# State-space stage: preparation of the next half-round laid out anew over the sixteen steps, convolution in quarters, three buffers for the scan

### What does this kernel compute?

```python
def _mamba(h, Win, Wconv, bconv, Wx, Wdt, bdt, Alog, Dp, Wout):
    x, z = jnp.split(h @ Win, 2, axis=-1)
    xp = jnp.pad(x, ((0, 0), (D_CONV - 1, 0), (0, 0)))
    x = sum((xp[:, k:k + h.shape[1], :] * Wconv[None, None, :, k] for k in range(D_CONV))) + bconv
    x = jax.nn.silu(x)
    dbc = x @ Wx
    dt = jax.nn.softplus(dbc[..., :DT_RANK] @ Wdt + bdt)
    Bm = dbc[..., DT_RANK:DT_RANK + D_STATE]
    Cm = dbc[..., DT_RANK + D_STATE:]
    dA = jnp.exp(dt[..., None] * -jnp.exp(Alog))
    dBx = dt[..., None] * Bm[:, :, None, :] * x[..., None]
    def step(hc, ins):                       # over positions
        dA_t, dBx_t, C_t = ins
        hc = dA_t * hc + dBx_t
        return (hc, jnp.einsum('bdn,bn->bd', hc, C_t))
    ...
    y = (y + Dp * x) * jax.nn.silu(z)
    return y @ Wout
```

### What was edited?

- The convolution of the next half-round stands as four quarters (two taps for one half of the positions) behind steps 0 to 3, instead of whole behind step 5. The x, B/C, B-parts and dt projections follow behind steps 5 to 7, the z projection moves from step 6, ahead of them, to step 9, behind them.
- In TensorE's program the sums over y of a step stand ahead of the preparation, not behind it. The output projection of the half-round before moves from step 3 to step 12, and its copy on ScalarE from 4 to 13.
- ScalarE follows: silu of x at step 4, silu of z by itself at step 11, the others at 6 to 10. It computes relu in place of identity for dt, so that the sum that ends softplus is a plain addition, and this moves from VectorE (step 12) to GpSimd (step 10).
- GpSimd's other pieces move: the residual of B from 10 to 8, dt·x from 12 to 13, adding the input from 5 to 15.
- Scan result and product with C have three buffers instead of two (`TRIO`), with the waits to match.

```diff
@@ -800,7 +800,7 @@
 
 
     K, M = keep, keep["m"]
-    RING = 4
+    RING, TRIO = 4, 3
     PARTS = 3 * 32
     Q = 2 * B
     ROUND = DS * Q
@@ -816,7 +816,7 @@
         dt, dtx = sb("m_dt", [P, 2, L]), sb("m_dtx", [P, 2, L])
         b_parts = sb("m_bparts", [PARTS, 2, L], bf16)
         c_row, da = sb("m_crow", [P, RING, L]), sb("m_da", [P, RING, L])
-        hs, hc = sb("m_hs", [P, 2, L]), sb("m_hc", [P, 2, L])
+        hs, hc = sb("m_hs", [P, TRIO, L]), sb("m_hc", [P, TRIO, L])
         gated, ob = sb("m_gated", [P, L]), sb("m_ob", [P, L])
         z, y = ps("m_z", [P, L]), ps("m_y", [P, L])
         bb = [ps(f"m_bb{i}", [P, L]) for i in range(2)]
@@ -832,54 +832,54 @@
                     mm = pe.matmul(out[:, halves[h]], lhsT, rhs(h), start=True, stop=True)
                 mm.then_inc(S[sig], 1)
             xs_j = lambda h: xs[:, j, halves[h]]
-            if n == 5:
-                if q:
-                    pe.wait_ge(S["dabs"], q)
-                if q >= 2:
-                    pe.wait_ge(S["ocp"], q - 1)
-                if q < 2:
-                    pe.wait_ge(S["wtap"], DC * (j + 1))
-                for h in range(2):
-                    for s in range(DC):
-                        lo, hi = h * HALF, (h + 1) * HALF
-                        if j == 0:
-                            lo = max(lo, s)
-                        else:
-                            hi = min(hi, L - s)
-                        by = -s if j == 0 else s
-                        mm = pe.matmul(z[:, lo:hi], w_tap[:, j, DC - 1 - s, :], K["h_T"][:, at + lo + by:at + hi + by],
-                                       start=(s == 0), stop=(s == DC - 1), skip_group_check=True)
-                mm.then_inc(S["xmm"], 1)
+            if n < DC:
+                h = n // 2
+                if n == 0:
+                    if q:
+                        pe.wait_ge(S["zcp"], q)
+                    if q >= 3:
+                        pe.wait_ge(S["ocp"], q - 2)
+                    if q < 2:
+                        pe.wait_ge(S["wtap"], DC * (j + 1))
+                for s in range(n % 2 * 2, n % 2 * 2 + 2):
+                    lo, hi = h * HALF, (h + 1) * HALF
+                    if j == 0:
+                        lo = max(lo, s)
+                    else:
+                        hi = min(hi, L - s)
+                    by = -s if j == 0 else s
+                    mm = pe.matmul(z[:, lo:hi], w_tap[:, j, DC - 1 - s, :], K["h_T"][:, at + lo + by:at + hi + by],
+                                   start=(s == 0), stop=(s == DC - 1), skip_group_check=True)
+                if n == DC - 1:
+                    mm.then_inc(S["xmm"], 1)
+            elif n == 5:
+                pe.wait_ge(S["xs"], q + 1)
+                project(z[0:DR + 2 * DS, :], w_x[:, j, :], xs_j, "dbcmm")
             elif n == 6:
-                pe.wait_ge(S["xs"], q + 1)
-                project(z, w_in[:, j, DI:2 * DI], lambda h: K["h_T"][:, at + h * HALF:at + (h + 1) * HALF], "zmm")
-            elif n == 7:
-                pe.wait_ge(S["zcp"], q + 1)
-                project(z[0:DR + 2 * DS, :], w_x[:, j, :], xs_j, "dbcmm")
-            elif n == 8:
                 pe.wait_ge(S["dbccp"], q + 1)
                 project(z[0:PARTS, :], w_b[:, j, :], xs_j, "bmm")
-            elif n == 9:
+            elif n == 7:
                 pe.wait_ge(S["bf"], q + 1)
                 project(z, w_dt[:, j, :], lambda h: dbc[0:DR, halves[h]], "dtmm")
+            elif n == 9:
+                pe.wait_ge(S["dabs"], q + 1)
+                project(z, w_in[:, j, DI:2 * DI], lambda h: K["h_T"][:, at + h * HALF:at + (h + 1) * HALF], "zmm")
 
         def prepare_ac(ac, q, n):
 
             j = q % 2
             rev = slice(None) if j == 0 else slice(None, None, -1)
-            if n == 6:
+            if n == 4:
                 ac.wait_ge(S["xmm"], q + 1)
                 if q >= 2:
-                    ac.wait_ge(S["y2"], q - 1)
+                    ac.wait_ge(S["y1"], q - 1)
                 ac.activation(xs[:, j, rev], z[:, :], ACT.Silu, bias=vec[:, j, 0:1]).then_inc(S["xs"], 1)
-                ac.wait_ge(S["zmm"], q + 1)
-                ac.activation(zs[:, j, rev], z[:, :], ACT.Silu).then_inc(S["zcp"], 1)
-            elif n == 8:
+            elif n == 6:
                 ac.wait_ge(S["dbcmm"], q + 1)
                 if q:
                     ac.wait_ge(S["rowput"], 16 * q)
                 ac.activation(dbc[:, :], z[0:DR + 2 * DS, :], ACT.Copy).then_inc(S["dbccp"], 1)
-            elif n == 9:
+            elif n == 7:
                 ac.wait_ge(S["bmm"], q + 1)
                 if q >= 2:
                     ac.wait_ge(S["bput"], DS * (q - 1))
@@ -887,51 +887,54 @@
                 if q:
                     ac.wait_ge(S["blo"], q)
                 ac.activation(b_res[:, :], z[0:PARTS, :], ACT.Copy).then_inc(S["bf"], 1)
-            elif n == 10:
+            elif n == 8:
                 ac.wait_ge(S["dtmm"], q + 1)
                 if q >= 2:
                     ac.wait_ge(S["dbx"], DS * (q - 1))
-                ac.activation(dt[:, j, :], z[:, :], ACT.Identity, bias=vec[:, j, 1:2]).then_inc(S["dtz"], 1)
+                ac.activation(dt[:, j, :], z[:, :], ACT.Relu, bias=vec[:, j, 1:2]).then_inc(S["dtz"], 1)
                 ac.activation(dtx[:, j, :], z[:, :], ACT.Abs, bias=vec[:, j, 1:2]).then_inc(S["dabs"], 1)
-            elif n == 11:
-
+            elif n == 9:
                 ac.wait_ge(S["dabs"], q + 1)
                 ac.activation(dtx[:, j, :], dtx[:, j, :], ACT.Exp, scale=-1.0).then_inc(S["dexp"], 1)
                 ac.wait_ge(S["dexp"], q + 1)
                 ac.activation(dtx[:, j, :], dtx[:, j, :], ACT.Ln, bias=1.0).then_inc(S["dln"], 1)
+            elif n == 10:
                 ac.wait_ge(S["bres"], q + 1)
                 for g in (1, 2):
                     ac.activation(b_parts[32 * g:32 * g + 32, j, :], b_res[32 * g:32 * g + 32, :], ACT.Copy)\
                       .then_inc(S["bmid"], 1)
-
-        def prepare_ve(ve, q, n):
+            elif n == 11:
+                ac.wait_ge(S["zmm"], q + 1)
+                if q >= 2:
+                    ac.wait_ge(S["y2"], q - 1)
+                ac.activation(zs[:, j, rev], z[:, :], ACT.Silu).then_inc(S["zcp"], 1)
+
+        def prepare_po(po, q, n):
 
             j = q % 2
-            if n == 12:
-                ve.wait_ge(S["dtz"], q + 1)
-                ve.wait_ge(S["dln"], q + 1)
-                ve.scalar_tensor_tensor(dt[:, j, :], dt[:, j, :], 0.0, dtx[:, j, :], ALU.max, ALU.add).then_inc(S["dt"], 1)
-
-        def prepare_po(po, q, n):
-
-            j = q % 2
-            if n == 10:
+            if n == 8:
                 po.wait_ge(S["bf"], q + 1)
                 po.wait_ge(S["bhi"], q + 1)
                 nc.gpsimd.tensor_tensor(b_res[:, :], b_res[:, :], b_parts[:, j, :], ALU.subtract).then_inc(S["bres"], 1)
+            elif n == 10:
+                po.wait_ge(S["dtz"], q + 1)
+                po.wait_ge(S["dln"], q + 1)
+                nc.gpsimd.tensor_tensor(dt[:, j, :], dt[:, j, :], dtx[:, j, :], ALU.add).then_inc(S["dt"], 1)
             elif n == 12:
                 po.wait_ge(S["bmid"], 2 * (q + 1))
+                po.wait_ge(S["dt"], q + 1)
                 if q:
                     po.wait_ge(S["hc"], DS * (q - 1) + n + 1)
                 nc.gpsimd.tensor_tensor(b_parts[64:96, j, :], b_res[64:96, :], b_parts[64:96, j, :], ALU.subtract).then_inc(S["blo"], 1)
                 po.wait_ge(S["blo"], q + 1)
+            elif n == 13:
                 po.wait_ge(S["dt"], q + 1)
                 po.wait_ge(S["xs"], q + 1)
                 nc.gpsimd.tensor_tensor(dtx[:, j, :], dt[:, j, :], xs[:, j, :], ALU.mult).then_inc(S["dtx"], 1)
 
         def prepare_sp(sp, q, n):
 
-            if n == 9:
+            if n == 7:
                 sp.wait_ge(S["dbccp"], q + 1)
                 if q >= 2:
                     sp.wait_ge(S["hc"], DS * (q - 1))
@@ -970,8 +973,10 @@
                 def project_out(q):
 
                     i = q % 2
-                    if q + 1 < Q:
-                        pe.wait_ge(S["dabs"], q + 2)
+                    if q + 2 < Q:
+                        pe.wait_ge(S["zcp"], q + 3)
+                    if q:
+                        pe.wait_ge(S["ocp"], q)
                     pe.wait_ge(S["y2"], q + 1)
                     for h in range(2):
                         mm = pe.matmul(z[DM * i:DM * i + DM, halves[h]], w_out[:, i, :], gated[:, halves[h]], start=True, stop=True)
@@ -984,7 +989,7 @@
                         pe.wait_ge(S["y1"], q)
                     pe.wait_ge(S["hc"], k + 1)
                     for h in range(2):
-                        mm = pe.matmul(y[:, halves[h]], K["ident"][:, :], hc[:, k % 2, halves[h]],
+                        mm = pe.matmul(y[:, halves[h]], K["ident"][:, :], hc[:, k % TRIO, halves[h]],
                                        start=(k % DS == 0), stop=(k % DS == DS - 1))
```

(28 more changed lines are left out.)

### What does the profiler show before the change?

The page is one execution under the profiler, slowest core; times in us unless marked ns, Lnnn a source line. Parts: engine busy times, 40 slices in busy tenths (PEclk is TensorE's granted clock), DMA queues, the critical chain, the costliest instruction groups (busy, mean ns, idle before and its releaser), DMA issues. The chain is left out here.

```text
span 2750.0 us, 37888 instructions
## 1 busy us (share of the span) xinstructions
PE 2215.1 (81%) x13700; PEld 1068.1 (39%) x13700; DVE 1822.1 (66%) x2265; ACT 1508.9 (55%) x2194; POOL 874.8 (32%) x696
## 2 busy tenths in 40 slices
PE   2437888887722999999999996699998688869998
PEld 1312333333200222222222222466655566656666
DVE  3518888888925788888888863866654699950111
ACT  2435444444400677777777775355454599963333
POOL 2206666666730000000000001533322488860000
PEclk8668899989965899999999998899999999989999
DMA  3222333333303021121121002000000300000000
GB/s 108 107 87 102 118 121 120 124 117 123 135 29 102 25 64 52 49 70 42 51 65 49 24 2 76 1 1 2 1 1 1 77 1 1 1 1 5 9 8 12
DMA packets 70973, 143.33 MB, mean 52 GB/s; under 512 B 28129, under 2 KB 37129, under 8 KB 67209
## 3 DMA queue, kind: packets, MB, share of 16 engines
q1 hardware_dynamic: 70792, 140.97, 15.7%
HBM read 122.51 MB, written 17.99 MB: 51 GB/s over the span
## 5 line engine op out<-in xcount | busy, mean ns | idle before, releaser
L680 ACT ACTIVATE b_probs<-b_score 128x512 f32<-128x512 f32 x1056 | 556.5, 603 | 330.1 <-PE b_score L619 316.0
L710 DVE TENSOR_REDUCE b_mpart<-b_small 128x2 f32<-128x1024 f32 x512 | 603.5, 1220 | 194.5 <-PE b_small L595 193.2
L1105 POOL TENSOR_TENSOR m_hc<-m_hs,m_crow 128x1024 f32<-128x1024 f32 x128 | 300.1, 2351 | 179.5 <-PE m_y L987 144.5
L619 PE MATMUL b_score<-b_q,b_k 77*128 77x512 bf16 x1024 | 320.8, 388 | 39.5 <-DMA b_qx<-b_mparts 35.6
L1074 DVE TENSOR_TENSOR_SCAN m_hs<-m_da,m_bb 128x1024 f32<-128x1024 f32 x128 | 292.7, 2287 | 44.1 <-POOL m_hc L1105 41.1
L987 PE MATMUL m_y<-m_hc,ident 128*128 128x512 f32 x512 | 277.4, 672 | 12.6 <-POOL m_hc L1105 12.4
L595 PE MATMUL b_small<-b_km,b_qm 50*128 50x512 bf16 x1024 | 209.0, 406 | 56.7 <-DMA b_qm<-q_mask 37.7
L1026 ACT ACTIVATE m_da<-m_dt,m_aneg 128x1024 f32<-128x1024 f32 x128 | 144.2, 1144 | 132.6 <-DVE m_hs L1074 131.9
L759 POOL CAST b_mparts<-b_mrow 33x128 bf16<-33x128 f32 x16 | 4.5, 283 | 609.4 <-DVE b_mrow L722 609.4
L595 PEld LDWEIGHTS b_small<-b_km,b_qm 50*128 50x128 bf16 x1024 | 49.2, 93 | 361.2 <-issue 245.9
L1690 PE MATMUL e_l<-phi,xn_T 128*128 128x256 f32 x512 | 129.1, 396 | 60.8 <-DVE e_e L1729 48.8
(11 more groups left out here) (279 smaller groups left out, 3670.3 us busy)
## 6 DMA issues: line engine op xcount, KB each, us to landing
m_crow<-bc_rows SPq DMA_DIRECT2D x128, 512.0 KB, 3.6
b_k<-k_parts SPq DMA_DIRECT2D x48, 192.0 KB
b_q<-q_parts SPq DMA_DIRECT2D x144, 64.0 KB
v_tiles<-a_vb SPq DMA_DIRECT2D x4, 2048.0 KB, 6.3
b_v<-v_tiles SPq DMA_DIRECT2D x2, 2048.0 KB, 9.0
xn_T<-v_tiles SPq DMA_DIRECT2D x2, 2048.0 KB, 10.2
q_parts<-a_spq SPq DMA_DIRECT2D x4, 768.0 KB, 3.8
k_parts<-a_spk SPq DMA_DIRECT2D x4, 768.0 KB, 5.3
```

What stands on the lines that cost most here:

```text
L619: mm = pe.matmul(out[:, :], kb[g][0:ROWS, j, t * P:(t + 1) * P], qb[g][0:ROWS, j, h * HALF:(h + 1) * HALF], start=True, stop=True)
L680: ac.activation(probs[:, m % 8, :], score[m % 3][:, :], ACT.Exp).then_inc(S["score_read"], 1)
L710: ve.tensor_reduce(mpart[:, s2, i:i + NT + 1:NT, h], src[:, :].rearrange("p (i n) -> p i n", i=2), AX.X, ALU.max).then_inc(S["small_read"], 1)
L1105: nc.gpsimd.tensor_tensor(hc[:, k % 2, :], hs[:, k % 2, :], c_row[:, k % RING, :], ALU.mult).then_inc(S["hc"], 1)
```

### How long did it take before?

| | |
|---|---|
| median of 3 executions | 2754.65 us (2749.53 to 2754.98) |
| profiled execution: own time / span | 2751.79 / 2750.0 us |
| mean granted TensorE clock over the span | 0.917 |
| busy over the span | PE 81%, DVE 66%, ACT 55%, POOL 32% |
| scan stage, first to last scan start | 214.6 to 763.7 us, 128 scans |
| GpSimd product with C | 2.35 us each, 128 of them |
| convolution of one half-round on TensorE | 16 matmul records (8 in the program) in 7.02 us |
| ScalarE busy in the half-round from 423 to 492 us | 34.95 of 69 us |
| GpSimd busy in it | 46.86 of 69 us |

### Did it help?

The kernel now needs 3.1% less time.

The changed kernel takes 2666.8 us (median of 4, 2663.74 to 2668.41) against 2752.09 us for the kernel before in the same comparison: ratio 0.9689, 95% interval 0.9675 to 0.9704, 85 us less. The forecast was counted from 2754.65 us, and the kernel before is 2.6 us lower in this comparison. The profiled execution has a span of 2661.6 us (2750.0 before), mean granted TensorE clock 0.931 (0.917).

A forecast was written before the change was run, and what follows sets the result against it. VectorE was taken to set the scan stage's pace. Seven half-rounds at 9.4 us less give 66 us, the last about 3, the prologue even: 2754.65 - 69 = 2686 us, range 2668 to 2714 us.

The forecast's parts named there:

- the late spread of B: Scan stage before the change: VectorE waited 24.9 us in all for the spread of B.
- the late buffers: Scan stage before the change: VectorE waited 41.1 us for GpSimd's product, which itself was waiting for TensorE.
- a step of 3.45 us on VectorE is the pace where nothing is late: Scan stage: each product and scan begins 3.45 us after the one before; 16 steps make 55.2 us a half-round.
- TensorE is nearly as full as VectorE: Scan stage: TensorE busy 55.78 us in 70.10 at clock 0.95, hardly any slack in 56.4 us; 4 us of waits left.
- a half-round took 69.93 us before: Scan stage, one half-round of 16 steps: 55.2 us steps, 1.2 gate, 5.4 sum, about 8 waits; new about 60.5 us.
- the last half-round gives 3 us and the prologue nothing: Last half-round, without preparation: about 3 us less from the third buffer; prologue about even, a shorter sum against one more table load.
- the 5.45 us sum leaving VectorE: Scan stage, each half-round: GpSimd does the sum instead, taking 5.45 us off VectorE.
- the order of TensorE's program frees buffers and the third buffer frees the scan: Scan stage: sums over y ahead of preparation free buffers before it; scan and GpSimd get a third buffer; no separate size.
- The way it could have been slower: Scan stage: TensorE stalls 2.8 us at five ScalarE waits, 14 us a half-round, about 2764 us; chance of slower 0.03.

### Why the prediction missed its range

The direction held, the size did not: 69 us were forecast, 85 us came, and the measured 2666.8 us lie just below the range that began at 2668. Of the mechanisms, the late spread of B and the late buffers were read rightly; the waits left at the end, and what the sum on VectorE costs, were not. The miss of the range is narrow: the range stands for 41 to 87 us less than 2754.65, and the 85 us measured against 2752.09 lie in that. The 16 us by which the gain was undersized are clear of noise.

**The main cause.** TensorE's program no longer makes VectorE wait. Two parts of the change carry it, of nearly the same size. With the convolution put back in one piece behind step 3 the changed kernel took 2704.0 us, 37 us more, and VectorE's waits for the spread of B rose from 4.0 to 39.6 us. With the preparation back ahead of the sums over y and two buffers instead of three it took 2702.6 us, 36 us more, and VectorE's waits for GpSimd's product rose from none to 41.1 us, as much as in the kernel before. The sum of softplus on VectorE adds 6 us on top of the latter (2708.5 us). These come to about 79 of the 85 us. Quarters and order were not taken back together, so what they share is not measured; what is left, about 6 us, was not taken apart (the prologue and the new places of the other pieces are in it).

**That a step of 3.45 us on VectorE is the pace where nothing is late: right.** The changed kernel comes to 58.3 us a half-round where VectorE's own work is 56.3.

**That TensorE is nearly as full as VectorE and so leaves 4 us of waits a half-round: the step that failed, and the main part of the miss.** TensorE is nearly as full: it was busy 52.10 of 58.30 us. The same 134 records had taken 55.78 us at a granted clock of 0.95, which is what the estimate went by; at 1.00 they took 52.10. But only 2.0 us of waits were left, and 1.3 of these are not TensorE's at all. TensorE's rows in the changed kernel show why, a spread, a sum and a piece of preparation:

```profile
482.30 0.60 PE L970 MATMUL m_bb<-m_bparts,m_pick 96*128 96x512 bf16 x2
482.73 1.88 PE L992 MATMUL m_y<-m_hc,ident 128*128 128x512 f32 x4
484.45 1.88 PE L832 MATMUL m_z<-h_T,m_win 128*128 128x512 f32 x4
```

From start to start the spread takes 0.43 us and the sum 1.72, so a step needs 2.15 us of TensorE in 3.45, and a piece of preparation 1.72 more. That is 0.4 us too much for one step, and TensorE makes the spread two steps ahead: through the four quarters in a row, from 451 to 480 us, VectorE did not wait once. 2.0 us too many in seven half-rounds are 14 us.

**That a half-round took 69.93 us before: too small a sample.** Between the first scan of the first and of the last half-round lie on average 70.6 us in the trace before (67.9 to 72.5), and 58.4 after: the one half-round that was read was shorter than the mean. 0.7 us in seven are 5 us. Measured from the traces the seven give 7 x 12.2 = 85 us, where 66 were forecast.

**That the last half-round gives 3 us and the prologue nothing: 1.6 and 2.7 us.** The silu of z and its projection stood in the prologue's chain and no longer do: ScalarE copies the projection to B and C at 187.69 us in place of 191.16. The size is uncertain, as the first scan starts anywhere from 210.7 to 213.5 us in runs whose prologue is the changed kernel's. With the seven half-rounds this makes 89.5 us for the stage; the spans of the profiled executions differ by 88.4 us and the medians by 85.3.

**That the 5.45 us sum leaving VectorE is 5.4 us gained: wrong as a cause.** Moved alone in the kernel before, it gained nothing (2760.95 against 2752.1 us, ratio 1.0032, interval 1.002 to 1.0044), since VectorE then waited for GpSimd in its place, 82.1 us in all against 41.1. Put back on VectorE in the changed kernel it cost nothing (2666.83 us): it took 1.2 to 1.4 us there in all but one half-round and fell into time in which VectorE would have waited for ScalarE. The length of 5.45 us hung on where GpSimd stood when the sum began, not on GpSimd being late in general: with the old order and two buffers, GpSimd late again, the sum put back on VectorE took 1.20 to 1.23 us each time.

**That the order of TensorE's program frees buffers and the third buffer frees the scan: one gain, not two.** Two buffers in the changed kernel take 2666.2 us and the old order with three buffers 2673.2, a loss of none and of 6 us; with both taken back it is 36 us. Each covers for the other: the order lets TensorE give the buffer back earlier by a piece of preparation, 1.7 us, and with a third buffer that time does not matter.

**The way it could have been slower, TensorE standing still at each wait for ScalarE: it did not happen.** Each of ScalarE's answers comes while TensorE does a spread and a sum: in the changed kernel TensorE waits for ScalarE's results 4.4 us in all between 212 and 620 us, 0.9 us at most, and that behind the silu of z. The price put on this way, 71 us a half-round and 2764 us, does not follow from its own terms either: 56.4 us without waits and five waits of 2.8 us are 70.4 us, 0.5 more than 69.93 in each of seven, which with the 3 us less of the last half-round gives about 2755 us.

What stays of waits comes mainly from ScalarE: 9.0 us of VectorE's waits in the stage end with its decay, 4.0 with the spread of B. ScalarE of the changed kernel around the silu of z:

```profile
492.54 1.28 ACT L910 ACT_TABLE_LOAD   x1
493.83 1.02 ACT L910 ACTIVATE m_zs<-m_z 128x1024 f32<-128x1024 f32 x1
494.87 1.28 ACT L1031 ACT_TABLE_LOAD   x1
496.17 2.19 ACT L1031 ACTIVATE m_da<-m_dt,m_aneg 128x1024 f32<-128x1024 f32 x2
```

The first of the two decays ends about 497.3 us and the scan that needs it starts at 497.41, 1.28 us late. The kernel before had both silus together and one pair of loads for them; the change pays a second pair. With a copy in place of that silu, which leaves the silu of z out, the kernel took 2659.2 us, 7.7 less, and this wait was gone; in the stage only 4.6 of the 9.0 us came through, as VectorE's gate now waited for TensorE (10.0 us in all, 4.5 in the changed kernel). The Trainium skill, "ScalarE: Activation LUTs", section "What ACT_TABLE_LOAD costs", puts the load at about 1283 ns with a drain of about 1380 ns beside it. The trace agrees on the load (1.28 us) and shows no room for the drain here: from the end of the silu (494.85) to the start of the decay (496.17) it is 1.32 us, and the measurement decides.

### What carries over to other kernels?

Before counting an operation that leaves the busiest engine as gained, ask what that engine would wait for in its place: here, with two buffers between the engines, the time came back as a wait. What paid was to make the late engine punctual (TensorE, late by a 7 us piece and by preparation ahead of the work that frees buffers). Cut long pieces of side work until what they run over the slack of a step is covered by the lead that the engine has: pieces of 1.7 us in a slack of 1.3 us held nothing up here, one of 7 us did. Put them behind the work that others wait for, and one of them where the engine would stand idle. A third buffer and an earlier release can be the same gain twice, so count them once.

### What did the runs show of the hardware?

- **TensorE's clock after a pause.** With the convolution in one piece TensorE did nothing for about 4 us behind step 1, and in the next 6.8 us the granted clock was 0.55, near the 1.2 GHz level, so that the spread and the two sums over y took 6.8 us; in the kernel before, after the same pause, it was 0.71 over 5.4 us. In the changed kernel four matmul records stand in that pause, the clock stays at 1.00, the 2.4 GHz level, and spread, two sums and a quarter take 5.6 us. Over 270 to 600 us the granted clock was 0.90 in the kernel before and 0.99 after. This was likely one reason why the quarters were worth 37 us and not the 23 expected of them; by the estimate from these rows the slow clock cost TensorE 2.9 us a half-round.
- **VectorE and GpSimd with operands in SBUF.** The sum of two SBUF operands took VectorE 1.2 us when it began ahead of GpSimd's product, and the product was then stretched from 2.35 to 3.24 us; begun 0.28 us behind a product it took 5.45 us and ended 1.09 us after two of them; begun in the second of three products it took 3.72 us and ended 1.09 us after the third. The Trainium skill, "SBUF — State Buffer", section "Who interferes with whom", says that issue order decides which of the two blocks. The runs agree; the wait here went on into GpSimd's next instruction, which followed without a gap. VectorE's scan, which has one operand in PSUM, kept 2.285 to 2.289 us throughout, whatever GpSimd did.
